# Attention: VectorE's sum over the parts of a finished tile is moved one step later

### What does this kernel compute?

```python
scores = jnp.einsum('bqhd,bkhd->bhqk', q, k) * scale        # 16 heads, 128 + 64 wide
scores = jnp.where(causal[None, None], scores, -jnp.inf)    # 4096 tokens
probs = jax.nn.softmax(scores.astype(jnp.float32), axis=-1).astype(q.dtype)
out = jnp.einsum('bhqk,bkhd->bqhd', probs, v)
```

### Which lines change?

VectorE's sum over the parts of a finished tile is issued in step n for a tile that ended in step n-4, where it was n-3. It now stands behind the maximum and the copy of one further step, and behind the weights of a tile that ended in step n-1, where there is one. The loop of VectorE gets one more round for it. TensorE's and ScalarE's programs stay as they are.

```diff
             n_wgt = 0
             n_o1 = 0
-            for n in range(NGRP + 3):
+            for n in range(NGRP + 4):
                 if n < NGRP:
...
-                if ends_tile(n - 3) and groups[n - 3][3] > 1:
-                    h, t, g, G, width, tile = groups[n - 3]
-                    c = col(n - 3) - G + 1
+                if ends_tile(n - 4) and groups[n - 4][3] > 1:
+                    h, t, g, G, width, tile = groups[n - 4]
+                    c = col(n - 4) - G + 1
                     n_o1 += 1
                     vec.wait_ge(c_o1, n_o1)
```

### What does the profiler show before the change?

One profiled execution on the slowest core, in us unless ns is written; L12 is line 12 of the kernel. 1 busy time (PEld: TensorE's weight loads), 2 busy tenths in 40 slices (PEclk: granted clock), 3 DMA queues, 4 the chain that ended last, 5 costly groups with the idle time before them and its releaser, 6 DMA issues.

```text
span 2884.7 us, 49150 instructions; the slowest of 8 cores (2877.9 to 2884.7 us)
## 1 busy us (share of the span) xinstructions
PE 2752.2 (95%) x18296; PEld 1490.9 (52%) x18296; DVE 1347.1 (47%) x2557; ACT 803.2 (28%) x1570; POOL 110.5 (4%) x211
## 2 busy tenths in 40 slices
PE   6999989999999999899999999999999999999997
PEld 4754336667666676544444444444444444444442
DVE  4332427778878778845598430212213030211216
ACT  2434006666666666511300000000000000000002
POOL 1100000000000000000000000000000000000000
PEclk9999999999999999999999999999999999999999
DMA  9744343400101000043556444444444444444412
GB/s 156 127 77 81 81 100 60 83 15 11 20 11 20 11 15 12 2 147 61 123 124 117 73 73 77 82 75 73 75 80 80 74 73 77 82 75 73 74 29 117
DMA packets 50083, 203.24 MB, mean 70 GB/s; under 512 B 5888, under 2 KB 18176, under 8 KB 33408
## 3 DMA queue, kind: packets, MB, share of 16 engines
q0 software_dynamic: 34752, 161.53, 32.3%
q1 hardware_dynamic: 15104, 38.57, 4.0%
HBM read 346.90 MB, written 14.68 MB: 125 GB/s over the span
## 4 chain that ended last, share of the span: by engine, by line
PE 83%; DVE 8%; issue 4%; ACT 3%; DMA 1%; DVEq 0%; SPq 0%; POOL 0%; ACTq 0%; POOLq 0%
PE pg L1086 17%; PE pu L1086 17%; PE pd L1104 16%; PE pkvA L329 4%; PE pd L1068 4%; PE pBC L720 3%; PE pSC L749 3%; PE pTC L782 3%; PE pkvA L382 3%; PE pSC L751 3%; PE pOC L795 3%; PE pkvA L422 3%; DVE nmx L868 2%; PE pBC L728 2%; DVE Pt L878 1%
## 5 line engine op out<-in xcount | busy, mean ns | idle before, releaser
L1086 PE MATMUL pg<-x1T,W 128*128 128x512 bf16 x2304 | 520.8, 379 | 1.7 <-ACT x1T L1120 1.7
L1086 PE MATMUL pu<-x1T,W 128*128 128x512 bf16 x2304 | 520.8, 379 | 0.0
L1104 PE MATMUL pd<-W,OH 128*128 128x512 bf16 x2304 | 500.6, 379 | 5.3 <-DVE xs L1230 5.3
L1245 DVE TENSOR_TENSOR OH<-gs,pu 128x512 bf16<-128x512 bf16 x144 | 99.0, 687 | 737.9 <-PE pu L1086 729.9
L1137 ACT ACTIVATE gs<-pg 128x512 bf16<-128x512 f32 x144 | 86.0, 597 | 1261.5 <-PE pg L1086 1261.4
L868 DVE TENSOR_REDUCE nmx<-pSC 128x1 f32<-128x1024 f32 x320 | 355.7, 1112 | 51.6 <-PE pSC L751 31.4
L836 ACT ACTIVATE P<-pSC,nmx 128x1024 bf16<-128x1024 f32 x320 | 328.5, 1027 | 171.1 <-DVE nmx L868 170.9
L1104 PEld LDWEIGHTS pd<-W,OH 128*128 128x128 bf16 x2304 | 223.9, 98 | 280.5 <-issue 13.5
L1086 PEld LDWEIGHTS pg<-x1T,W 128*128 128x128 bf16 x2304 | 225.3, 98 | 273.2 <-issue 1.9
L1086 PEld LDWEIGHTS pu<-x1T,W 128*128 128x128 bf16 x2304 | 225.4, 98 | 271.6
L1227 DVE TENSOR_TENSOR xs<-xs,pd 128x512 f32<-128x512 f32 x256 | 175.6, 688 | 255.6 <-PE pd L1104 255.6
(11 more groups left out here) (172 smaller groups left out, 2078.6 us busy)
## 6 DMA issues: line engine op xcount, KB each, us to landing
W<-wgu POOLq DMA_DIRECT2D x72, 1024.0 KB, 8.2
W<-wdn POOLq DMA_DIRECT2D x36, 1024.0 KB, 8.2
W<-xz POOLq DMA_DIRECT2D x24, 512.0 KB, 8.5
W<-wo POOLq DMA_DIRECT2D x4, 2048.0 KB, 35.2
xs<-xr SPq DMA_DIRECT2D x8, 1024.0 KB, 16.0
stg<-rw SPq DMA_DIRECT2D x16, 512.0 KB, 5.0
out<-xs SPq DMA_DIRECT2D x8, 1024.0 KB, 4.0
W<-wqd POOLq DMA_DIRECT2D x12, 512.0 KB, 5.9
```

What stands on the lines that cost most here:

```text
L1086: mm = ten.matmul(bank[:], gu(gi)[:, o:o + 128], x1T[:, dc * TOK + tt * 512:dc * TOK + tt * 512 + 512], start=(dc == 0), stop=(dc == NDC - 1))
L1104: mm = ten.matmul(pd(n), OH[:, o:o + 128], wd(u)[:, ic * 512:ic * 512 + 512], start=(ic == 0), stop=(ic == 7))
```

### What were the times without the change?

| | us |
|---|---|
| time, median of 3 runs | 2888.07 (2885.55 to 3123.02) |
| the profiled execution's own time | 2885.73 |
| its span on the slowest core | 2884.7 |
| TensorE busy (matmul) | 2752.2 (95%) |
| VectorE busy | 1347.1 (47%) |
| ScalarE busy | 803.2 (28%) |
| granted TensorE clock, mean of the 8 cores | 0.990 to 0.994 |

### What did the forecast say?

TensorE was taken to bound the attention stage, with VectorE close behind. 60% of 52 us of TensorE's waits, 31 us, plus 5 us in the last head gave 36 us less: 2852 us, range 2832 to 2882 us.

### What happened to the run time?

Change in run time: -1.1%.

The kernel with the change takes 2856.69 us (median of four runs, 2855.62 to 2857.93). The ratio to the kernel before is 0.9894, with a 95% interval of 0.988 to 0.9908: on 2888.07 us that is 30.6 us less (26.6 to 34.7). The kernel before took 2888.07 us in its first runs (median) and 2885.25 to 2886.14 us in the runs beside the experiments.

The account below looks back on a forecast made before the run.

Parts of the forecast that it names:

- the cause: Attention stage: VectorE's waits of 73.3 us for ScalarE's scaled part leave; the next maximum and copy come earlier for TensorE.
- the rival: Theory B of the experiments, VectorE's order: 66 us of summing no longer stand ahead of awaited work; no chance given.
- The step that failed: Attention stage: ceiling of about 52 us of TensorE's waits for the copy, plus some 5 us in the last head.
- the last head: It has no rebuilding and goes at VectorE's pace: six sums at 0.87 us each, some 5 us gained.
- The share of 60%: Of TensorE's 52 us of waits for the previous probability copy, 60% comes back, that is 31 us.
- one wait of TensorE's for each sum: Attention stage: TensorE's transpose waits 89 times, 52.4 us, for the copy; with 95 or so sums, nearly one each.
- the two reasons given for what would stay: Some of 52 us stays: three steps without rebuilding at each head's end; moved sum shares two steps with following tile's weights.
- The way to the other side: Sum delays the following maximum and exponential, later bank release holds value products: 0.35 us each, 33 us more, 2921 us.

### Why was the prediction right about the cause and too high in the size?

**The cause held.** The main cause of the 30.6 us is that VectorE no longer stands still, with the next step's maximum and copy queued behind it, until ScalarE has scaled the first part of a finished tile. That wait was 74.5 us in 95 of 96 sums and is gone. With only the wait taken out and the sum left in its old place (the first part missing from the output), the kernel took 2851 to 2854 us, ratio 0.9885 (0.9865 to 0.9904): all of the gain. With the sum in the new place and ScalarE's scaling moved behind it, VectorE waited 59.7 us again, and the profiled execution took 2878.87 us, some 7 us under the kernel before. So the new place matters in the main because ScalarE's part is ready there; the rival, that the gain lay in doing urgent work ahead of the sum, falls as the main cause.

**Why the wait was there.** It was a loop within one step, here in the kernel before (start us, us, operation, idle before):

```profile
899.17 1.23 DVE L868 TENSOR_REDUCE nmx<-pSC 128x1 f32<-128x1024 f32 x1 [0.62 <-PE pSC L751]
...
900.48 0.69 DVE L878 COPY Pt<-pTC 128x1024 bf16<-128x1024 bf16 x1
900.52 1.11 ACT L836 ACTIVATE P<-pSC,nmx 128x1024 bf16<-128x1024 f32 x1
...
901.61 0.37 ACT L851 ACTIVATE accC<-pOC,fac 128x128 f32<-128x128 f32 x1
```

VectorE's maximum ended at 900.40, ScalarE's exponential needed it and ran from 900.52 to 901.63, its scaling from 901.61 to 901.98 came behind, and VectorE began the sum at 902.08. In these 1.68 us VectorE had one copy of 0.69 us. The scores of the next step were there at about 901.3, and their maximum began at 903.25. The Trainium skill, page "PSUM — Partial Sum Buffer", section "Engine vs sequencer instructions", says that the queues of ScalarE and VectorE are strict FIFO; the trace agrees, with that maximum 1.9 us behind its scores. After the change the maximum of the like step began 0.33 us after its last matmul had begun.

**The step that failed: a part of the wait was priced twice.** The prediction took TensorE's 52.4 us of waits for the copy as the most that could come back in the heads with rebuilding jobs, let 60% of it, 31 us, come back, and added 5 us for the last head, which has no rebuilding. But the 52.4 us were read over 400 to 1230 us, and the last head begins at 1189.8: 9.3 of them lie in it. The fifteen heads ahead of it had 43.1 us. Their waits in the kernel before (422.6 to 1189.7 us) and in the kernel after (422.6 to 1164.9 us):

```profile
PE pTC L782 <- DVE Pt L878: 43.1, 77, 1.8
```

```profile
PE pTC L782 <- DVE Pt L878: 22.0, 37, 0.9
```

From the first maximum to that of the last head these fifteen heads became 24.8 us shorter (767.1 to 742.3 us), where 31 were forecast. The last head became 3.9 us shorter (46.8 to 42.9 us between its first and last maximum), where 5 were forecast. Together that is 28.7 us of the span for the forecast 36. The time, 2856.69, is near the 2852 forecast and inside its range.

**The share of 60% came out near, in part by luck.** On the right base, 24.8 of 43.1 us is 58%. But TensorE's named waits in these heads fell by 21.1 us only, 49%; its busy time there fell by another 4.6 us (718.5 to 713.9), which the sum did not have. Ends of matmuls are modelled, so a part of a wait may stand in the rows as busy time; that is not shown.

**There was not one wait of TensorE's for each sum.** The prediction took 89 waits beside some 95 sums for that. A head has 20 steps and six sums. Counted by step, 38.8 of TensorE's 56.6 us stood behind three of the six (the waits of steps 8, 12 and 18), and the change left 0.9 us of them. The other three sums, for which VectorE waited 32.1 of its 74.5 us, had 4.0 us behind them. What came back, 11.2 us, stands in step 19, behind a moved sum: 3.2 us before, 14.4 after, and 5.9 with no sum on VectorE at all.

**Of the two reasons given for what would stay, one held.** The first was the end of the head: in its last three steps, which have no side job for TensorE, TensorE waited 35.6 us in all before and 22.2 of the remaining 30.3 after; much of the wait moved from step 18 to step 19. That VectorE's own work is part of it is shown by the kernel without any sum on VectorE, 2839.78 us and 22.0 us of waits; what makes the rest is open. The other reason, that the moved sum now shares two steps with the weights of the following tile, cost little: these are steps 11 and 14, ahead of the copies for the transposes of steps 13 and 16, and the waits there rose from 1.7 to 3.7 us in all heads together.

**The way to the other side did not happen.** The sum was feared to delay the next maximum, and the later release of the output bank TensorE's value products. ScalarE's wait for the maximum went from 170.9 to 81.1 us, and TensorE waited for the release once, 0.5 us.

**Each wait had its own price.** With only the first three sums of a head moved, three runs took 2871.21 to 2871.90 us: 14 us, about half. VectorE's wait of 74.5 us was worth 30.6 us, 0.4 us for one as a mean over sums of very unequal price.

### What carries over to other kernels?

Where an engine waits for a partner that itself waits for this engine's result of the same step, look for the work that stands behind the wait and is ready. Here, taking up the partner's result one step later removed the wait with as many instructions as before, and the buffer that is held a step longer for it was waited for once, 0.5 us. The Trainium skill, page "Perfetto Trace Analysis", section "Optimization Strategy", says to look for the gaps of the most contended engine and for what would end them; here that gap, TensorE's wait for a copy, pointed to VectorE, and VectorE's own idle time ahead of the sum to the cause. To size the gain, take the bottleneck's wait and not the helper's idle time (74.5 us here, of which 30.6 came back), cut it by stage before you price the stages, so that no wait is counted in two of them, and expect a part of it to reappear elsewhere (11.2 us in step 19 here).

### What was not expected?

A wait put back one step later did not return to the same length: 59.7 us against 74.5. And ScalarE's 128x128 scaling took 395 ns on average where it read the constant from SBUF, against 365 ns from the PSUM bank in the kernel before; it cost no time that shows, since that kernel is as fast as the change.
